# Routed experts: rows scattered straight to their expert slots, in place of a one-hot compaction

### What does this kernel compute?

```python
scores = softmax(xf @ gate_w.T)                      # xf: 2048 x 128
_, idx = top_k(scores + gate_b, 6)
flat_e = idx.reshape(-1); order = argsort(flat_e)    # stable: token order inside an expert
pos = arange(T * 6) - starts[se]; tok = order // 6
xb = zeros((64, 64, 128)).at[se, pos].set(xf[tok], mode='drop')
h = silu(xb @ w1[e].T) * (xb @ w3[e].T)              # hidden size 88
yb = h @ w2[e].T
wf = weights[order] * (pos < 64)
y = zeros_like(xf).at[tok].add(yb[se, min(pos, 63)] * wf[:, None])
z = (silu(xf @ ws1.T) * (xf @ ws3.T)) @ ws2.T        # shared expert
x = layernorm(x + y + z)
```

### What was edited?

VectorE computes for every token its six slot numbers (expert x 64 + rank, with a number past the end for a token that finds its expert full) directly from the ranks in PSUM, and the one-hot factors, the TensorE sums over them, their accumulation in `comps`, the read-out of the table and POOL's running sum across experts go. During stage A, POOL scatters each tile's rows (tokens and scores, 768 bytes) to `taken_rows` in DRAM, 24 transfers of 128 rows for a group: 16 after the group's ranking and eight between the norms of the next group, all 24 at once for the last group. `taken_rows` is filled with zeros first, by two transfers at the start. The expert stage reads contiguous rows and writes contiguous products to `made_rows`. POOL then gathers the products, six rows a token, 24 transfers for a group: those of the first group after the expert stage, those of the others between the norms of stage B.

```diff
-            once(pe, R0("hot_ready"), g, s)
-            once(pe, R0("part_ready"), g, s)
-            for q in range(E0 // QE):
-                for t in range(ST):
-                    first = (ST * s + t) * E0 + q * QE
-                    last = mm(PS[:, (a, d)[q // 2], (q % 2) * 256:(q % 2) * 256 + 256],
-                              oh1[:, first:first + QE, :].rearrange("p e c -> p (e c)"),
-                              rhs2[:, first:first + QE, :, :].rearrange("p e v c -> p (e v c)"), start=(t == 0), stop=(t == ST - 1))
-            last.then_inc(R0("comp_mm"), 1)
...
-            m = scan[:, 0, tl, 32:32 + E0]
-            yield from ch.step(V.tensor_scalar(m, rep[:, tl, 0:E0], GONE, None, ALU.is_equal))
-            V.tensor_copy(lg[:, tl, :], m)
-            V.tensor_copy(mask_b[:, tl, :], m).then_inc(R0("mask_ready"), 1)
+            yield from ch.step(V.tensor_scalar(lg[:, tl, :], rep[:, tl, 0:E0], GONE, None, ALU.is_equal))
+            V.tensor_copy(mask_b[:, tl, :], lg[:, tl, :]).then_inc(R0("mask_ready"), 1)
             once(d, R0("sil_ready"), g, s)
             once(d, R0("h3_mm"), g, s)
             V.tensor_tensor(hz[:, s, :], PS[0:I0, bcc, :], sil[:, s, :], ALU.mult).then_inc(R0("hz_ready"), 1)
             yield
             once(d, R0("pos_mm"), g, s)
 
-            yield from ch.step(V.scalar_tensor_tensor(c1[:, te], bank(bd)[:, 0:NE], 1.0, lg[:, tl, :].rearrange("p t e -> p (t e)"), ALU.add, ALU.mult))
-            yield from ch.step(V.tensor_scalar(pos[:, te], c1[:, te], 1.0, None, ALU.subtract))
+            V.tensor_scalar(over[:, tl, :], tiles(bd, E0), CAP - 0.5, float(2 * SLOTS), ALU.is_ge, ALU.mult)
+            yield from ch.step(V.tensor_tensor(code[:, tl, :], tiles(bd, E0), bcast(co["ebase"], 1, ST), ALU.add))
+            yield from ch.step(V.tensor_tensor(code[:, tl, :], code[:, tl, :], over[:, tl, :], ALU.add))
+            yield from ch.step(V.scalar_tensor_tensor(code[:, tl, :], code[:, tl, :], float(SLOTS + 1), lg[:, tl, :], ALU.min, ALU.mult))
+            for t in range(tl.start, tl.stop):
+                last = V.max(v8[:, t, :], code[:, t, :])
+            yield from ch.step(last)
+            V.tensor_scalar(dest[:, bass.ds(g * GT + ST * s, ST), :], v8[:, tl, :], 1.0, 0.0, ALU.subtract, ALU.max)\
+             .then_inc(R0("dest_ready"), 1)
             if s == STREAMS - 1:
 
                 yield from ch.step(V.tensor_reduce(msum[:], lg[:].rearrange("p t e -> p e t"), AX.X, ALU.add))
                 yield from ch.step(V.tensor_tensor(carry[:], carry[:], msum[:], ALU.add))
-
-            yield from ch.step(V.tensor_scalar(c1[:, te], pos[:, te], 3.5, 0.125, ALU.subtract, ALU.mult))
-            yield from ch.step(V.tensor_scalar(c1[:, te], c1[:, te], MAGIC, MAGIC, ALU.add, ALU.subtract))
-            V.tensor_tensor(oh1[:, te, :], bcast(c1[:, te], 2, 8), bcast(co["low"], 1, NE), ALU.is_equal)
-            yield from ch.step(V.scalar_tensor_tensor(c2[:, te], c1[:, te], -8.0, pos[:, te], ALU.mult, ALU.add))
-            V.tensor_tensor(oh2[:, te, :], bcast(c2[:, te], 2, 8), bcast(co["low"], 1, NE), ALU.is_equal).then_inc(R0("low_ready"), 1)
-            yield "step"
-            once(d, R0("low_ready"), g, s)
-
-            d.wait_ge(R0("rank_ready"), g + 1)
-            for t in range(tl.start, tl.stop):
-                last = V.tensor_tensor(rhs2[:, t * E0:(t + 1) * E0, 1, :], oh2[:, t * E0:(t + 1) * E0, :],
-                                       bcast(scan[:, 0, t, 32:32 + E0], 2, 8), ALU.mult)
-            last.then_inc(R0("hot_ready"), 1)
-            yield
-            once(d, R0("comp_mm"), g, s)
-            for i, bk in enumerate((ba, bd)):
-                last = V.tensor_tensor(comps[:, i * 512:(i + 1) * 512], bank(bk), comps[:, i * 512:(i + 1) * 512], ALU.add)
-            ch(last)
             once(d, R0("z_mm"), g, s)
             V.tensor_tensor(XR[:, bass.ds(g * GT + ST * s, ST), :], tiles(bb), x[:, tl, :], ALU.add).then_inc(R0("xr_done"), 1)
...
-            d.wait_ge(sem("y_in"), g * 16 + 16)
+            d.wait_ge(sem(f"y_in{s}"), g * (16 * TOP0 * ST) + 16 * TOP0 * ST)
...
-            zv = ybuf.rearrange("(c p n) d -> c p (n d)", c=GROUPS, p=P)
-            tab_v = table.rearrange("(p t) w -> p t w", p=P)
+            zv = taken_rows.rearrange("(c p n) w -> c p (n w)", c=2, p=P)
+            for c in range(2):
+                sp.dma_start(zv[c], yrows[:].rearrange("p n d -> p (n d)")).then_inc(sem("zeroed"), 16)
+            sp.dma_start(made_rows[SLOTS:SLOTS + 1, :], yrows[0:1, 0, :]).then_inc(sem("zeroed"), 16)
...
-                sp.dma_start(zv[bass.ds(g, 1), :, :].rearrange("c p n -> (c p) n"),
-                             yrows[:].rearrange("p n d -> p (n d)")).then_inc(sem("zeroed"), 16)
-                sp.wait_ge(R0("tab_ready"), g * 2 + 2)
-                sp.dma_start(tab_v[:, bass.ds(g * GT, GT), :], tab[:]).then_inc(sem("tab_out"), 16)
...
-            sp.wait_ge(sem("pick_ready"), 1)
-            for i, w in ((0, 2), (1, 4)):
-                sp.dma_start(slots[i].rearrange("n s -> (n s)").rearrange("(q p c) -> p q c", q=4, c=8),
-                             idxw[:, w, :].rearrange("p (q c) -> p q c", q=4)).then_inc(sem("slots_out"), 16)
-            sp.wait_ge(sem("slots_out"), 16 * 2)
-            sp.dma_start(idx_l[:], slots.rearrange("i n s -> n i s")).then_inc(sem("slots_in"), 16)
+            rows_v = taken_rows.rearrange("(n p) w -> p n w", p=P)
+            made_v = made_rows[0:SLOTS, :].rearrange("(n p) d -> p n d", p=P)
+            sp.wait_ge(sem("scattered"), 16 * TOP0 * TILES)
+            for c in range(8):
+                sp.dma_start(xb[:, 4 * c:4 * c + 4, :], rows_v[:, 4 * c:4 * c + 4, :]).then_inc(sem(f"rows_in{c}"), 16)
             for c in range(8):
 
                 if c + WB < 8:
...
                 if c + 2 < 8:
                     sp.wait_ge(sem("ey_mm"), c + 1)
                     second_weights(c + 2)
+                sp.wait_ge(sem("yb_ready"), 4 * c + 4)
+                sp.dma_start(made_v[:, 4 * c:4 * c + 4, :], yb[:, 4 * c:4 * c + 4, :]).then_inc(sem("made"), 16)
...
-            sp.wait_ge(sem("scattered"), 16 * PAIRS)
-            yv = ybuf.rearrange("(p n) d -> p n d", p=P)
...
-                sp.wait_ge(sem("y_used"), g * 2 + 2)
-                sp.dma_start(yrows[:], yv[:, bass.ds(g * GT * TOP0, GT * TOP0), :]).then_inc(sem("y_in"), 16)
...
-            with pool.Fori(0, GROUPS) as g:
-                for n in range(LN_FIRST):
-                    norm(n, g, LN_FIRST)
...
-                for i in range(6):
-                    w = 1 << i
-                    a_, b_ = scan[:, i % 2], scan[:, 1 - i % 2]
-                    ch(G.tensor_tensor(b_[:, :, 32:32 + E0], a_[:, :, 32:32 + E0], a_[:, :, 32 - w:32 + E0 - w], ALU.add))
-                ch(G.tensor_tensor(scan[:, 0, :, 32:32 + E0], scan[:, 0, :, 32:32 + E0], bcast(vb[:], 2, E0), ALU.add))
-                G.tensor_scalar(vb[:], vb[:], float(GT * TOP0), None, ALU.add).then_inc(R0("rank_ready"), 1)
-                pool.wait_ge(R0("rank_ready"), g + 1)
-            pool.wait_ge(sem("idx_ready"), 1)
-            pool.wait_ge(sem("tab_out"), 16 * GROUPS + 16)
-            for n in range(PAIRS):
-                nc.gpsimd.indirect_dma_start(xb[:, n, :], None, table, bass.IndirectOffsetOnAxis(idx_u[:, 0, n:n + 1], 0))\
-                  .then_inc(sem(f"gathered{n // 4}"), 16)
-            pool.wait_ge(sem("zeroed"), 16 * GROUPS)
-            for n in range(PAIRS):
-                pool.wait_ge(sem("yb_ready"), n + 1)
-                nc.gpsimd.indirect_dma_start(ybuf, bass.IndirectOffsetOnAxis(idx_u[:, 1, n:n + 1], 0), yb[:, n, :], None,
-                                             bounds_check=ROWS - 1, oob_is_err=False).then_inc(sem("scattered"), 16)
-
...
+            def scatter(g, first, last):
+                for i in range(first, last):
+                    s, t, k = i // (ST * TOP0), i // TOP0, i % TOP0
+                    if i == first or i % (ST * TOP0) == 0:
+                        pool.wait_ge(R0("dest_ready"), STREAMS * g + s + 1)
+                    G.indirect_dma_start(taken_rows, bass.IndirectOffsetOnAxis(dest[:, GT * g + t, k:k + 1], 0), tab[:, t, :], None,
+                                         bounds_check=SLOTS - 1, oob_is_err=False).then_inc(sem("scattered"), 16)
+
+            def gather(g, s):
+                if g:
+                    pool.wait_ge(sem("y_used"), STREAMS * (g - 1) + s + 1)
+                for i in range(ST * s * TOP0, ST * (s + 1) * TOP0):
+                    G.indirect_dma_start(yrows[:, i, :], None, made_rows,
+                                         bass.IndirectOffsetOnAxis(dest[:, GT * g + i // TOP0, i % TOP0:i % TOP0 + 1], 0))\
+                     .then_inc(sem(f"y_in{s}"), 16)
+
+            part = 16
+            for g in range(GROUPS):
+                for n in range(STREAMS):
+                    norm(g * LN_FIRST + n)
+                if g:
```

(100 more changed lines are left out.)

### Where does the old version spend its time?

One profiled execution on the slowest core, in us unless ns is written; L12 is line 12 of the kernel. 1 busy time (PEld: TensorE's weight loads), 2 busy tenths in 40 slices (PEclk: granted clock), 3 DMA queues, 4 the chain that ended last, 5 costly groups with the idle time before them and its releaser, 6 DMA issues.

```text
span 1151.0 us, 15947 instructions
## 1 busy us (share of the span) xinstructions
PE 793.7 (69%) x5452; PEld 563.9 (49%) x5452; DVE 667.5 (58%) x1906; ACT 384.5 (33%) x730; POOL 129.0 (11%) x164
## 2 busy tenths in 40 slices
PE   3856856757519743756678697578697678697796
PEld 2544544535308642533456554355454455454574
DVE  5466486475721005557656658656658656658665
ACT  2514324234202211543125263125363125353232
POOL 0020020110227640000000000000000000000000
PEclk8677668667655555776589899589899589899698
DMA  5012021120058851017000035000025000023000
GB/s 175 1 32 73 0 54 51 32 73 0 14 126 121 161 197 39 2 68 224 1 1 1 1 113 180 11 1 1 1 100 193 11 1 1 1 91 128 10 1 10
DMA packets 36571, 66.13 MB, mean 57 GB/s; under 512 B 21353, under 2 KB 26513, under 8 KB 35099
## 3 DMA queue, kind: packets, MB, share of 16 engines
q1 hardware_dynamic: 31835, 60.81, 16.1%
q0 software_dynamic: 2560, 3.43, 3.1%
q10 hardware_dynamic: 2112, 1.05, 0.3%
HBM read 39.40 MB, written 27.69 MB: 58 GB/s over the span
## 4 chain that ended last, share of the span: by engine, by line
issue 65%; PE 17%; DVE 8%; POOL 4%; DMA 3%; ACT 2%; SPq 0%; POOLq 0%; DVEq 0%; ACTq 0%
PE PS L594 3%; PE PS L548 3%; PE PS L554 2%; POOL rstd L1274 2%; PE PS L607 1%; PE PS L483 1%; POOL late L1286 1%; PE PS L328 1%; DVE mx L937 1%; DVE work L935 1%; DVE work L938 1%; PE PS L431 1%; PE PS L416 1%; PE PS L425 1%; DMA slots<-idxw 1%
## 5 line engine op out<-in xcount | busy, mean ns | idle before, releaser
L1084 DVE SCALAR_TENSOR_TENSOR acc<-PS,gate,acc 128x128 f32<-128x128 f32 x512 | 143.9, 344 | 128.7 <-PE PS L554 128.6
L554 PEld LDWEIGHTS PS<-late,land 128*128 128x128 f32 x1024 | 145.4, 208 | 104.7 <-issue 104.2
L554 PE MATMUL PS<-late,land 128*128 128x128 f32 x1024 | 149.1, 293 | 30.2 <-DVE acc L1084 30.2
L548 PE MATMUL PS<-comps,late 128*128 128x512 f32 x256 | 152.8, 683 | 19.9 <-ACT land L735 13.6
L1274 POOL TENSOR_TENSOR rstd<-ve,half 128x2 f32<-128x2 f32 x64 | 43.7, 702 | 908.5 <-DVE ve L837 908.5
L735 ACT ACTIVATE land<-PS 128x512 f32<-128x512 f32 x128 | 76.9, 601 | 129.4 <-PE PS L548 129.0
L669 ACT ACTIVATE work<-work 128x1024 f32<-128x1024 f32 x48 | 51.0, 1063 | 144.3 <-DVE work L938 144.0
L425 PE MATMUL PS<-cst,work 128*128 128x128 f32 x384 | 68.8, 338 | 42.1 <-ACT work L669 42.1
L425 PEld LDWEIGHTS PS<-cst,work 128*128 128x128 f32 x384 | 55.2, 174 | 56.2 <-ACT work L669 55.7
L431 PEld LDWEIGHTS PS<-vexp,work 128*64 128x64 f32 x1536 | 63.2, 174 | 27.3 <-issue 24.4
L328 PE MATMUL PS<-cst,x 128*128 128x128 f32 x64 | 20.2, 420 | 79.9 <-DVE x L843 79.8
(11 more groups left out here) (191 smaller groups left out, 1248.2 us busy)
## 6 DMA issues: line engine op xcount, KB each, us to landing
relbuf<-big SPq DMA_DIRECT2D x16, 1016.0 KB, 5.0
work<-in_w SPq DMA_DIRECT2D x24, 352.0 KB, 9.7
big<-relbuf SPq DMA_DIRECT2D x32, 256.0 KB, 4.0
ybuf<-yrows SPq DMA_DIRECT2D x4, 1536.0 KB, 7.6
yrows<-ybuf SPq DMA_DIRECT2D x4, 1536.0 KB, 8.0
ctx<-in_ctxT SPq DMA_DIRECT2D x16, 256.0 KB, 6.2
late<-in_keys SPq DMA_DIRECT2D x1, 2048.0 KB, 10.3
late<-in_values SPq DMA_DIRECT2D x1, 2048.0 KB, 15.0
```

The source lines that it names most:

```text
L548: mm(bank(hidden[e % n]), keys[:, e, :], xT2, start=True, stop=True).then_inc(F1("he_mm"), 1)
L554: last = mm(PS[:, output[(e - 1) % n], t * D:(t + 1) * D], he[:, (e - 1) % 2, t * P:(t + 1) * P], values[:, e - 1, :], start=True, stop=True)
L1084: last = V.scalar_tensor_tensor(acc[:, t, :], PS[:, output[(e - 1) % n], t * D:(t + 1) * D], gate[:, t, e - 1:e], acc[:, t, :], ALU.mult, ...
```

### How long did it take before?

| | before |
|---|---|
| median of three executions | 1150.97 us |
| the profiled execution's own time | 1152.87 us |
| its span | 1151.0 us |
| TensorE busy | 793.7 us (69%) |
| VectorE (DVE) busy | 667.5 us (58%) |
| ScalarE busy | 384.5 us (33%) |
| GpSimd (POOL) busy | 129.0 us (11%), 164 instructions |
| granted TensorE clock, mean | 0.757 |
| first layer norms of the four groups of stage A, on POOL | 26.64, 102.03, 177.20, 252.78 us |

### Did it help?

Slower: a run takes 3.5% more time than it did.

| | before | after |
|---|---|---|
| median, us | 1150.66 (1149.08 to 1153.8) | 1190.95 (1190.26 to 1191.91) |
| span of the profiled execution, us | 1151.0 | 1188.8 |
| VectorE busy, us | 667.5 | 617.3 |
| POOL busy, us | 129.0 | 230.2 |
| instructions | 15947 | 15782 |

The changed kernel is slower: its time is 1.0347 times that of before, with a 95% interval of 1.0324 to 1.0371. VectorE lost 50 us of work and the kernel became 40 us longer, so the place of each has to be read.

The account below looks back on a forecast made before the run. The prediction took latency, not an engine's busy time, to bind where the change acts. From 1151 us: stage A tails -9, zeros +7, hand-over to stage B +19, contention +3, expert stage -3, giving 1168 us, range 1146 to 1190.

Parts of the forecast that it names:

- the hand-over from the experts to the second layer: After the experts: a store, 24 gathers and a landing before POOL's first norm, about 35 us against 16.1, plus 19 us.
- a landing of 2 us: Hand-over from the experts to stage B: after 24 gathers (31 us), landing adds 2 us before POOL's first norm.
- Stage A, the second term that was off: Group tails in stage A: 11 us go, 16 scatters delay the next norm some 8, three groups give minus 9 us.
- The last group's scatters: Hand-over to the experts: 24 scatters with landing and reading back take about 39 us against 39.9, no gain.
- The zeros at the start: Start of the kernel: 3.1 MB of zeros go ahead of the first tokens at about 430 GB/s, plus 7 us.
- The expert stage: Expert stage: may save 3 us without its indirect transfers.
- Contention in stage B: Stage B: later gathers fit between norms, with plus 3 us for contention around the relative-position transfers.
- The rival that the prediction named: Stage A scatters delay no norm, three tails save 11 us each, experts lose a 6 us stall: 1138 us; faster, chance 0.18.

### Why was the prediction right in its direction and too small in its size?

The prediction was slower, at 1168 us with a range up to 1190, by the sum 1151 - 9 + 7 + 19 + 3 - 3. Measured were 1190.95 us, just outside. The direction and the place of the main loss were right. The sum fell short by 11 us in the hand-over to the second layer, 7 us in stage A and 5 us in stage B; the zeros and the experts came out 5 us better than forecast together, and 2.6 us more than before between the last norm and the end stay unexplained. Step by step:

**The main cause: the hand-over from the experts to the second layer (forecast +19 us, measured +30).** The first layer's second half starts with a sum over six product rows for each token. Before, products were scattered in token order while experts were still running, and one load of 1.5 MB brought them in: 15.7 us from the last product to that sum. After, POOL can gather only when the last product is stored: 2.3 us for the store, 29.7 us to issue 24 gathers one after another, 17.1 us from the start of the last issue to its landing. With 22 of these 24 gathers left out (and the second layer's weight loads put behind them) the kernel took 1148.35 us, against 1187.55 us with all 24 on the same chip; before took 1154.88 us there. In the traces the stretch from the last product to the first norm behind it grew from 23.1 to 53.2 us, 30.1 of the 37.8 us between the spans. Up to the landing it grew by 33 us; 3 us came back because the first stream's sum was done by then. Between that sum and the second stream's, VectorE stood idle for 12.2 us in program order; no run tells what another order would give.

**The step that failed is "a landing of 2 us" for the last gather of the hand-over.** The prediction gave no source for it. The issue time was forecast well (31 us, measured 29.7), the landing was 17.1 us. Moving the 4 MB of weight loads away left 12.6 us of it. Giving each partition its own zero row instead of one that all share left 2.4 us, with the weight loads in their old place, and took the kernel from 1.0347 to 1.0199 times the time before, 17 us. By the reference's routing of these inputs 11,759 of 12,288 choices find their expert full, and every one of them read the same 512-byte row in DRAM. Such reads held the DMA engines at a share of 0.92 for 41 GB/s; the same reads spread over 128 rows took 0.19 for 54 GB/s.

The Trainium skill, in the page "DMA: Bandwidth & Descriptors", section "Anatomy of one DMA — SWDGE (gpsimd) path", gives a transfer issued by GpSimd as about 2.0 us plus its bytes at 436 GB/s; for a gather of 64 KB an estimate by it is 2.15 us. The run with 128 zero rows comes near it (2.4 us each); the kernel with one shared zero row does not (up to 17.1 us), so here the rule fits gathers of rows that lie apart and not those of one shared row.

The trace of before already had a warning. Its gathers of token rows read row 0 for each of the slots that nobody fills (of 4,096 slots only 12,288 - 11,759 = 529 are filled). The prediction took POOL's pace from that trace, but not the time to landing of those transfers. The trace's answer for the table reads of the kernel before (durations in ns, then the time from issue to landing) has it:

```profile
L1293 POOL DMA_INDIRECT late<-table,idx_u x32: 942/946/1223, 334.3 to 373.4; - x32
...
DMA to landing us min/median/max: 3.1/9.3/17.4
```

A landing of up to 17.4 us, in a stretch where the DMA engines were 0.88 to 0.96 busy for 105 to 159 GB/s. Loads of expert weights ran beside these gathers, but they were not what filled the engines: from 340 to 380 us the queue of POOL's transfers held them for 66.8% of the time with 2.41 MB, the queue of the loads for 20.2% with 2.29 MB. No run gave the empty slots rows of their own here, so the shared row 0 as the cause is likely but not shown.

**Stage A, the second term that was off (forecast -9 us, measured -1.8).** The forecast was that the tail of a group, VectorE's last operations in it, gets 11 us shorter, and that POOL's 16 scatters hold the next group's first norm for 8 of these. The mechanism was right: the tail fell from 16.5 to 5.0 us, and the norm ran 7.1 to 8.9 us after its statistics were ready. But the statistics came only 8.5 to 10.2 us earlier. The term was a small difference of two large ones: from the second pair of norms of a group to the first of the next, 39.8 us before became 38.4, so 1.4 us stayed in each of three groups and not 3. The following stretch, with eight scatters in it, grew by 2.3 us in three groups together. TensorE was busy 27.3 us in it, at a granted clock of 0.69, where before it was 25.7 us at 0.74 (third and fourth group), so the lower clock can account for it without the scatters; no run separates the two. With 8 instead of 16 scatters ahead of the norm the three groups took 19 us less in the trace and the kernel 1162.97 us, 1.0071 times before, so the prediction also saw rightly that program order on POOL, and not the work itself, ate this gain. It did not say that the gain could be had by a different split.

**The last group's scatters (forecast 0, measured -0.6 us)** were right: 24 scatters in a row take what the old read-out of indices took.

**The zeros at the start (forecast +7, measured +4.5 us)**: right in kind. The 3.1 MB of zeros were issued at 6.9 us and the token loads behind them landed 10.2 us after their issue, against 3.7 and 4.2 us before, some 6 us later; the first norm came 4.5 us later. No run took this apart.

**The expert stage (forecast -3, measured -5.7 us)**: a stall in the chain of waits before is gone:

```profile
384.89 6.21 issue
```

The trace of before would fit the same cause as above: while expert weights were loaded, the DMA engines were 0.88 to 0.96 busy with gathers beside the loads, and with the new contiguous reads they are 0.50 to 0.69 busy. No run isolated this.

**Contention in stage B (forecast +3, measured +6.2 in the first group and +1.5 in the rest).** The gathers did collide with the relative-position transfers: moved away from them, the first group took 131.1 us, before 132.4, after the change 138.6. With separate zero rows it took 134.5. The 1.5 us in the later groups were still there with separate zero rows (569.8 us before, 571.3 after the change, 571.9 then); their cause is open.

The rival that the prediction named, a faster kernel at 1138 us because the scatters delay no norm, was not what the change does, but it was not far from what it can do: with 8 scatters ahead of the norm and separate zero rows the median of four executions was 1147.32 us, against 1152.61 us for before on the same chip. The four ran from 1135.91 to 1155.74 us, so this is level with before and not clearly faster.

### What carries over to other kernels?

The price of a gather here hung on its indices: ask how many of them are equal, padding and dropped entries above all, and try rows of their own for such entries. When work moves from one side of a serial hand-over to the other, count the transfers that can start only after the last producer; 24 issues of 1.25 us are 30 us, however idle the issuing engine was before. An engine that runs small jobs on the critical path between its transfers needs them placed by the time at which those jobs come due, and the difference of two large estimates there deserves a wide range.

### What did the runs show of the hardware?

- 128 rows of 512 bytes gathered by one indirect transfer landed in 2.4 us when each partition had a zero row of its own, also beside 4 MB of weight loads. With nearly all of them the same row, in a queue of such gathers, the DMA engines were full at 39 GB/s and the landing grew to 12.6 us with the weight loads moved away, 17.1 us with them. With the weight loads moved behind the gathers, 18 such gathers (after the first six) took from about 430 to 462.2 us: as an estimate 1.8 us each, or 14 ns for a row if the reads go one after another, which no run shows.
- POOL issued indirect transfers at a steady 1.25 to 1.28 us each (single ones near the head of a row up to 1.7), whether VectorE worked beside it (85 to 107 us in stage A) or stood still (418 to 448 us), and whether nearly all of a scatter's rows were out of bounds or not.
- Scatters whose rows are nearly all out of bounds load the DMA engines little: a share of 0.02 at 1 GB/s from 105 to 115 us in the changed kernel, with seven scatters issued.
- Four executions of one kernel on one chip, that with 8 scatters and separate zero rows, spread by 20 us in the order of their granted clocks (1135.91 us at 0.770, 1155.74 us at 0.749).
